# A graph layer on one core: counting woven into the first seven pairs' sums, twelve pairs of slots in place of eight

### What does this kernel compute?

```python
h = maximum(layernorm(x), 0)
hW = einsum('nd,tdf->tnf', h, W_edge) + b_edge[:, None, :]
msg = hW[etypes, src]
seg = dst * 16 + etypes
counts = segment_sum(ones, seg)
msg = msg / counts[seg][:, None]          # mean over edges of one type into one node
agg = segment_sum(msg, dst)
hN = einsum('nd,tdf->tnf', h, W_node) + b_node[:, None, :]
out = x + relu(hN[ntypes, arange(N)] + agg)
```

### What was edited?

- `SLOTS` 8 becomes 12, and with it the landing semaphores 16 become 24.
- The counting is no longer ahead of the sums. Two of its 14 batches run before each of the first seven pairs' sums, on TensorE and on VectorE. Its results go to other banks (`misc`, `out_ps`, both halves of `node_ps`), and its comparison table lies in `union_b`. TensorE waits for the last copies of the counts, and makes block 0's features, ahead of pair 7.
- VectorE adds the accumulators ahead of pair 7's one-hots, makes the table of present pairs one pair later and the inverse three pairs later.
- Block 0 is scaled at the fourth pair of the second group, not at the end of the first; its edge products and its finish move back accordingly.
- The first group (pairs 3 to 10) fetches no tile: pair 10's second tile is gathered, and fetch f serves group f + 1.

The diff with little context, shifted to the left:

```diff
--- before
+++ after
@@ -47,7 +47,7 @@
     AHEAD = 128
-    SLOTS = 8
+    SLOTS = 12
     TURN = 2 * SLOTS
@@ -135,8 +135,7 @@
-count_of = oh[:, :, :, :].rearrange("p o a c -> p (o a c)")[:, 0:WQ * 4 * CB].rearrange(
-    "p (n c) -> p n c", n=WQ)
+count_of = union_b[:, CN:CN + WQ * 2 * CB].bitcast(F16).rearrange("p (n c) -> p n c", n=WQ)
@@ -165,7 +164,12 @@
 node_ps = ps("node_ps", [P, K, P])
-out_ps = ps("out_ps", [P, P])
+out_ps = ps("out_ps", [P, 512])
+node_flat = node_ps[:, :, :].rearrange("p k n -> p (k n)")
+count_a = [misc[0:R, :], node_flat[0:R, 0:512]]
+count_v = [out_ps[0:R, :], node_flat[0:R, 512:1024]]
@@ -249,9 +253,12 @@
-def sp_load_row(sp, b, p):
-    sp.wait_ge(row_used, b + 1)
-    tile = 2 * (LATE + PPB * b + PPB - 1) + 1
+def fetch_pair(f):
+    return LATE + PPB * (f + 1) + PPB - 1
+def sp_load_row(sp, f, p):
+    sp.wait_ge(row_used, f + 1)
+    tile = 2 * fetch_pair(f) + 1
     sp.dma_start(src_row[:, p, :],
@@ -280,7 +287,7 @@
     act.wait_ge(fetch_mm, b + 2)
-    nc.scalar.activation(G[:, 2 * slot_of(LATE + PPB * b + PPB - 1) + 1, :], misc[:, 0:2 * D],
+    nc.scalar.activation(G[:, 2 * slot_of(fetch_pair(b)) + 1, :], misc[:, 0:2 * D],
                          ACT.Copy).then_inc(fetched, 1)
@@ -376,7 +383,7 @@
 def is_fetched(pair, a):
-    return a == 1 and pair != PAIRS - 1 and pair >= LATE and (pair - LATE) % PPB == PPB - 1
+    return a == 1 and pair != PAIRS - 1 and pair >= LATE + PPB and (pair - LATE) % PPB == PPB - 1
@@ -430,8 +437,9 @@
             for g in range(4):
-                if not (first and g < 2):
-                    sp_load_row(sp, 4 * i + g, g % 2)
+                f = 4 * i + g - 1
+                if f >= 2:
+                    sp_load_row(sp, f, f % 2)
                 sp_load_rc(sp, 4 * i + g, g % 2)
@@ -587,7 +595,7 @@
                     last = nc.scalar.activation(cnt_q[(q + v) % 2][:, bass.ds(at[v], WQ)],
-                                                acc[2 + q][0:R, v * WQ:(v + 1) * WQ], ACT.Copy)
+                                                count_a[q][:, v * WQ:(v + 1) * WQ], ACT.Copy)
                 last.then_inc(c_out, 1)
@@ -602,7 +610,8 @@
                 act_node(act, b + 1, (g + 1) % 2)
-                act_fetch(act, b)
+                if b >= 1:
+                    act_fetch(act, b - 1)
         body(0, True)
@@ -657,24 +666,19 @@
-        def count(i, first):
-            for q in range(2):
-                pe.wait_ge(c_oh, 2 * i + q + 1)
-                if not first:
-                    pe.wait_ge(c_out, 2 * i + q)
-                    pe.wait_ge(c_out_v, 2 * i + q)
-                for v in range(CB):
-                    for a in range(4):
-                        bank = acc[2 + q] if v < CA else acc[q]
-                        last = nc.tensor.matmul(bank[0:R, v * WQ:(v + 1) * WQ],
-                                                tcnt[:, q, :, 4 * v + a], ncnt[:, q, :, 4 * v + a],
-                                                start=(a == 0), stop=(a == 3))
-                last.then_inc(c_mm, 1)
-        count(0, True)
-        for i in range(1, CITERS):
-            count(i, False)
-        pe.wait_ge(w_in, 64)
+        def count(batch):
+            q = batch % 2
+            pe.wait_ge(c_oh, batch + 1)
+            if batch >= 2:
+                pe.wait_ge(c_out, batch)
+                pe.wait_ge(c_out_v, batch)
+            for v in range(CB):
+                bank = count_a[q] if v < CA else count_v[q]
+                for a in range(4):
+                    last = nc.tensor.matmul(bank[:, v * WQ:(v + 1) * WQ],
+                                            tcnt[:, q, :, 4 * v + a], ncnt[:, q, :, 4 * v + a],
+                                            start=(a == 0), stop=(a == 3))
+            last.then_inc(c_mm, 1)
@@ -692,31 +696,36 @@
             last.then_inc(pair_mm, 1)
-        pe.wait_ge(c_out_v, 2 * CITERS + 1)
         for j in range(LATE):
-            if j == 2:
-                pe.wait_ge(c_out, 2 * CITERS + 1)
+            count(2 * j)
+            count(2 * j + 1)
             sums(j, j, slot_of(j), (j - LATE) % 4, 0)
-        pe_node(pe, 0, 0)
+        pe.wait_ge(w_in, 64)
...
             for u in range(BODY):
-                if u % PPB == PPB - 1:
-                    pe.wait_ge(fetched, 4 * i + u // PPB + 2)
+                g, v = u // PPB, u % PPB
+                before = not (first and g == 0)
+                if v == PPB - 1 and before:
+                    pe.wait_ge(fetched, 4 * i + g + 1)
+                if first and LATE + u < CITERS:
+                    count(2 * (LATE + u))
+                    count(2 * (LATE + u) + 1)
+                if first and LATE + u == CITERS:
+                    pe.wait_ge(c_out, 2 * CITERS + 1)
+                    pe.wait_ge(c_out_v, 2 * CITERS + 1)
+                    pe_node(pe, 0, 0)
                 added = u if first else LATE + i * PER + (u - 3 if u >= 4 else u - 5)
...
                 sums(pair, (u + LATE) % 4, slot_of(pair), u % 4, added)
-                g, v = u // PPB, u % PPB
-                before = not (first and g == 0)
+                edges = (4, 5) if first and g == 1 else (2, 3)
                 if v == 0 and before:
                     pe_out_node(pe, 4 * i + g - 1, (g - 1) % 2)
-                if v == 2 and before:
-                    pe_out_edge(pe, 4 * i + g - 1, (g - 1) % 2, 0)
-                if v == 3 and before:
-                    pe_out_edge(pe, 4 * i + g - 1, (g - 1) % 2, 1)
-                if v in (4, 5, 6):
-                    pe_fetch(pe, 4 * i + g, v - 4)
+                if v in edges and before:
+                    pe_out_edge(pe, 4 * i + g - 1, (g - 1) % 2, edges.index(v))
+                if v in (4, 5, 6) and before:
+                    pe_fetch(pe, 4 * i + g - 1, v - 4)
                 if v == 6:
@@ -931,29 +940,25 @@
-        def count_out(q, at):
+        def count_out(batch, at):
+            q = batch % 2
             for v in range(CA, CB):
                 last = nc.vector.tensor_copy(cnt_q[(q + v) % 2][:, bass.ds(at[v - CA], WQ)],
-                                             acc[q][0:R, v * WQ:(v + 1) * WQ])
+                                             count_v[q][:, v * WQ:(v + 1) * WQ])
             last.then_inc(c_out_v, 1)
+        def count_step(batch):
+            at = windows(quad_i, batch * CB + CA, CB - CA, DVE)
+            dve.wait_ge(c_mm, batch + 2)
+            if batch + 2 < 2 * CITERS:
+                count_oh(batch + 2, batch % 2)
+            count_out(batch, at)
         dve.wait_ge(count_set, 1)
-        dve.wait_ge(cnt_zeroed, 2)
         count_oh(0, 0)
         count_oh(1, 1)
-        for i in range(1, CITERS):
-            for q in range(2):
-                at = windows(quad_i, (2 * i + q - 2) * CB + CA, CB - CA, DVE)
-                dve.wait_ge(c_mm, 2 * i + q)
-                count_oh(2 * i + q, q)
-                count_out(q, at)
-        for q in range(2):
-            batch = 2 * CITERS - 2 + q
-            at = windows(quad_i, batch * CB + CA, CB - CA, DVE)
-            dve.wait_ge(c_mm, batch + 2)
-            count_out(q, at)
+        dve.wait_ge(cnt_zeroed, 2)
@@ -971,28 +976,32 @@
         dve.wait_ge(seg_ready, 1)
-        dve.wait_ge(c_mm, 2 * CITERS + 1)
         onehot(1, seg[:, 0:2])
...
             ahead = j + LATE
+            count_step(2 * j)
+            count_step(2 * j + 1)
             onehot(j, seg[:, 2 * ahead:2 * ahead + 2])
...
-        dve.wait_ge(c_out, 2 * CITERS + 1)
-        dve.wait_ge(c_out_v, 2 * CITERS + 1)
-        dve.wait_ge(cnt_zeroed, 2)
-        nc.vector.tensor_tensor(cnt[:, 0:NB * P], cnt[:, 0:NB * P], cnt_q[1][:, 0:NB * P],
-                                ALU.add).then_inc(cnt_ready, 1)
-        dve.wait_ge(cnt_ready, 1)
-        nc.vector.tensor_scalar(bsel[0:R, :], cnt[:, 0:NB * P], 1.0, None, ALU.min).then_inc(ind_ready, 1)
-        dve.wait_ge(count_set, 2)
-        dve.wait_ge(cnt_moved, 32)
-        nc.vector.tensor_scalar(rc_w, rc_w, 1.0, H_SCALE, ALU.max, ALU.mult).then_inc(cvec, 1)
-        dve.wait_ge(cvec, 1)
-        nc.vector.reciprocal(rc_w, rc_w).then_inc(rc_ready, 1)
+        def counts_sum():
+            dve.wait_ge(c_out, 2 * CITERS + 1)
+            dve.wait_ge(c_out_v, 2 * CITERS + 1)
+            nc.vector.tensor_tensor(cnt[:, 0:NB * P], cnt[:, 0:NB * P], cnt_q[1][:, 0:NB * P],
+                                    ALU.add).then_inc(cnt_ready, 1)
+        def counts_present():
+            dve.wait_ge(cnt_ready, 1)
+            nc.vector.tensor_scalar(bsel[0:R, :], cnt[:, 0:NB * P], 1.0, None, ALU.min).then_inc(ind_ready, 1)
+        def counts_inverse():
+            dve.wait_ge(cnt_moved, 32)
+            nc.vector.tensor_scalar(rc_w, rc_w, 1.0, H_SCALE, ALU.max, ALU.mult).then_inc(cvec, 1)
+            dve.wait_ge(cvec, 1)
+            nc.vector.reciprocal(rc_w, rc_w).then_inc(rc_ready, 1)
@@ -1004,11 +1013,26 @@
+                if first and LATE + u < CITERS:
```

(22 more changed lines are left out.)

### What does the profiler show before the change?

One profiled execution on the slowest core, in us unless ns is written; L12 is line 12 of the kernel. 1 busy time (PEld: TensorE's weight loads), 2 busy tenths in 40 slices (PEclk: granted clock), 3 DMA queues, 4 the chain that ended last, 5 costly groups with the idle time before them and its releaser, 6 DMA issues.

```text
span 575.5 us, 9581 instructions
## 1 busy us (share of the span) xinstructions
PE 424.4 (74%) x3143; PEld 353.8 (61%) x3143; DVE 363.4 (63%) x913; ACT 172.7 (30%) x402; POOL 410.4 (71%) x384
## 2 busy tenths in 40 slices
PE   0249929796887697688669668869776967686797
PEld 0249817675676476567558557657664856575586
DVE  5965569846764665764665766557656657746743
ACT  1932433413312412421341242133224124303410
POOL 9075088877777777777777777777777777777750
PEclk9999978977987897888788989779878879977989
DMA  6461037423423423433442332333334234423320
GB/s 161 114 158 38 2 65 245 155 65 123 125 65 123 128 65 116 130 87 96 128 129 62 128 125 79 109 123 97 97 120 128 60 118 132 116 73 123 124 49 9
DMA packets 32496, 60.34 MB, mean 105 GB/s; under 512 B 7416, under 2 KB 22836, under 8 KB 29236
## 3 DMA queue, kind: packets, MB, share of 16 engines
q1 hardware_dynamic: 19372, 34.83, 18.5%
q0 software_dynamic: 11776, 24.14, 15.7%
q10 hardware_dynamic: 1296, 0.71, 0.5%
HBM read 56.01 MB, written 3.65 MB: 104 GB/s over the span
## 4 chain that ended last, share of the span: by engine, by line
PE 63%; issue 14%; DMA 13%; DVE 4%; POOL 3%; ACT 1%; SPq 1%; DVEq 0%; POOLq 0%; ACTq 0%
PE acc L690 19%; PE out_ps L337 18%; PE misc L276 11%; DMA G<-h_table,src_t 10%; PE acc L670 5%; PE out_ps L328 5%; POOL G L390 3%; PE node_ps L317 3%; DMA xs<-in_x_dram 2%; PE out_ps L330 1%; ACT union_a L540 1%; SPq L402 1%; PE misc L337 1%; DMA cnt_table<-union_b 1%; DVE union_b L987 1%
## 5 line engine op out<-in xcount | busy, mean ns | idle before, releaser
L390 POOL DMA_INDIRECT G<-h_table,src_t x368 | 396.9, 1078 | 146.1 <-issue 95.1
L690 PE MATMUL acc<-oh,G 128*128 128x384 f16 (+1 forms) x784 | 145.0, 317 | 114.9 <-issue 67.5
L970 DVE TENSOR_TENSOR S<-S,acc 128x384 f32 x196 | 108.2, 552 | 160.4 <-PE acc L690 159.9
L690 PEld LDWEIGHTS acc<-oh,G 128*128 128x128 f16 x784 | 76.9, 104 | 167.4 <-issue 96.7
L337 PE MATMUL out_ps<-w_all,union_a 128*128 128x128 f32 x768 | 124.5, 331 | 0.0
L337 PEld LDWEIGHTS out_ps<-w_all,union_a 128*128 128x128 f32 x768 | 120.8, 247 | 0.8
L961 DVE TENSOR_SCALAR oh<-iota,seg 128x224 f16<-128x224 f16 (+1 forms) x396 | 103.8, 314 | 10.8 <-issue 10.8
L283 ACT ACTIVATE G<-misc 128x256 f16<-128x256 f32 x24 | 9.2, 384 | 271.9 <-PE misc L276 271.9
L276 PE MATMUL misc<-hh,union_c 128*128 128x256 f16 x600 | 78.3, 275 | 0.0
L276 PEld LDWEIGHTS misc<-hh,union_c 128*128 128x128 f16 x600 | 59.0, 99 | 5.6
L309 ACT ACTIVATE S<-zcol 128x2048 f32<-128x2048 f32 x23 | 43.9, 1909 | 59.1 <-DVE union_a L353 59.1
(11 more groups left out here) (97 smaller groups left out, 171.5 us busy)
## 6 DMA issues: line engine op xcount, KB each, us to landing
union_b<-rc_table SPq DMA_DIRECT2D x25, 1024.0 KB, 4.8
G<-h_table,src_t POOLq DMA_INDIRECT x368, 2.6
h_table<-hh SPq DMA_DIRECT2D x5, 320.0 KB, 2.6
src_row<-in_src_dram SPq DMA_DIRECT2D x24, 64.0 KB, 3.0
out_dram<-os SPq DMA_DIRECT2D x24, 64.0 KB
xs<-in_x_dram SPq DMA_DIRECT2D x4, 320.0 KB, 5.2
w_all<-in_L_gnn_W_node_dram SPq DMA_DIRECT2D x1, 512.0 KB
xs<-in_x_dram SPq DMA_DIRECT2D x1, 256.0 KB
```

The source lines that it names most:

```text
L390: nc.gpsimd.indirect_dma_start(out=G[:, slot, :], out_offset=None, in_=h_table[:, :], in_offset=bass.IndirectOffsetOnAxis(ap=index, axis=0 ...
L690: last = nc.tensor.matmul(window[:, :, 0:w], G[:, 2 * g_slot + a, part * D:(part + 1) * D], oh[:, o, a, 0:R * w].rearrange("p (t n) -> p t ...
L970: nc.vector.tensor_tensor(span, span, acc[bank][:, 0:R * W].rearrange("p (t n) -> p t n", n=W), ALU.add).then_inc(s_add, 1)
```

### What were the times without the change?

| | |
|---|---|
| median of three runs | 578.05 us |
| the profiled execution | 577.35 us, its span 575.5 us, granted clock 0.881 |
| TensorE | 424.4 us busy (74%), 3143 matmuls |
| VectorE | 363.4 us (63%) |
| ScalarE | 172.7 us (30%) |
| GpSimd | 410.4 us (71%), 384 instructions, 368 of them gathers |
| DMA | 60.34 MB, mean 105 GB/s |

### Did it help?

Faster: a run takes 3.0% less time than it did.

The changed kernel took 563.02 us (median of four runs, 559.95 to 564.96) against 578.67 us (576.15 to 582.0): a ratio of 0.970, with a 95% interval of 0.965 to 0.975.

What follows compares the result with a forecast made beforehand. GpSimd's gathers were taken as the bound, with TensorE following. 577.35 - 18.34 (hole) + 1.25 (extra gather) + 2.0 (collisions) = 562.3 us; forecast's own range 557.5 to 566.2, overall range 558 to 568.

Steps and rivals of the forecast that it cites:

- The hole: GpSimd's 18.64 us wait for a slot between sixteenth and seventeenth gather would shrink to the usual gap: -18.34 us.
- The tile that is gathered: On GpSimd, the first group's odd tile becomes a gather instead of a fetch: +1.25 us.
- The collisions: Gathers slowed beside VectorE's work in the weave: +2.0 us, bounds +1.1 and +4.4; long operations taken as 0.
- the 0.098: Loss in us per gather in the weave, interpolated between two rows by VectorE's busy share, taken as 70%.
- The 563.8 us of that reading: Alternative total if counting's one-hots cost gathers nothing and the weave's 14 tensor_scalars cost up to 3.5 us.
- The weave's length: TensorE's first seven pairs with counting between: 5.2 us a pair, pair 6 summed at 73.6 us, 75.7 at the upper bound.
- The chain of the inverse: VectorE after the weave: inverse near 87.8 us, block 0's scaling ending 97.3; smallest slot margins 4 and 5 us.
- rival A: Slots still bind: weave or inverse chain 5 to 10 us late, GpSimd waits; 564 to 569 us, chance 0.11.
- The tail: From the last gather's end to the span's end: 18.2 us, expected unchanged, 0.
- B: Weave gathers collide at the dense rate or above, mean above 1.13 us: 566 to 570 us, chance 0.09.
- C: The weave runs in series, TensorE and VectorE waiting for each other, GpSimd standing 23 us: 585 us, chance 0.03.
- D: Gain not kept: TensorE sets the end or another release holds GpSimd; 575 to 578 us, chance 0.04.

Runs made afterwards that it cites:

- e2: The kernel before with twelve pairs of slots instead of eight, counting still ahead of all sums: 573.39 us, 0.990 of before.
- e3: The changed kernel with each block's scaling on VectorE as four instructions instead of one: 539.30 us, 0.930 of before.
- e5: The changed kernel with scaling in four, sum of counts in five, present-pairs table in four, fetch one-hot parts in two, fourteen pairs of slots: 527.46 us.
- e6: The changed kernel with each block's scaling on VectorE in two instructions instead of one: 544.62 us, 0.937 of before.
- e1: The changed kernel with eight pairs of slots instead of twelve, the weave kept: 573.73 us, 0.989 of before.
- e4: The changed kernel with counting's one-hots for one type and one node only from the third batch on, counts therefore wrong: 561.16 us, one run.
- e7: The kernel before with each block's scaling on VectorE in four instructions instead of one: 555.24 us, 0.959 of before.

### Why was the prediction right, point by point?

**The bound** was GpSimd, as read from the earlier trace rows. That is shown: shortening what it waits for (e2), shortening its own instructions (e3, e5, e6) and making it wait (e1) each moved the end.

**The hole**: -18.34 us worked out, and no wait above 0.3 us is left. Exact.

**The tile that is gathered**: one gather more, +1.25 us. Exact.

**The collisions** are the term that was too small: +2.0 us worked out, +4.6 measured in the profiled executions (402.4 - 396.9 us busy, less one gather of 0.94). By its parts, each gather counted with what it starts beside: the weave's 29 gathers lost 0.13 us each and not 0.098, 3.8 us, which less the 0.8 of before is +3.0; the counts' long operations held two gathers, 3.87 + 2.40, in place of one of 4.79, which is +0.5 us, inside the bounds; the gathers beside the 23 scalings of the groups lost 32.9 us where they had lost 31.2, +1.7; and with one fetch less those beside the fetches' one-hots lost 6.7 us where they had lost 7.4, -0.7. The last two were not in the sum. The loss beside the scalings is also what differs from run to run: I read 31 to 34 us in the profiled executions of the five kernels with the scaling in one piece (before, changed, e1, e2 and e4). With all this the terms give -18.3 + 1.25 + 4.6 = -12.5 us, the 12.4 us that lie between the two profiled executions; the medians lie 15.65 us apart, the prediction -15.1 between. That the sum came within 0.7 us of the median, while the changed kernel's own runs lie up to 5 us apart, is luck.

The way to the 0.098 was not right either. It went by VectorE's busy share, taken as 70%; the share was 62% (24.09 of 38.80 us), at which the same two rows give 0.075. What counts is not the share but whether a gather starts beside an operation that holds it, and how long that still runs (e3, e4).

The Trainium skill, "SBUF — State Buffer", section "Who interferes with whom", has the shared ports held for a whole VectorE instruction. The trace agrees: a gather that starts beside a scaling ends 0.81 to 0.83 us after the scaling does. The section also has it that a tensor_tensor doesn't keep GpSimd from writing descriptors, which it calls inferred, and, in a sentence that the prediction left out, that a VectorE instruction with two SBUF inputs contends with a GpSimd instruction that reads SBUF. The trace fits both: a gather takes its indices from `src_t` in SBUF, and a scaling holds it only where it starts, not once it runs. A tensor_scalar holds a running one too: in the earlier trace rows the gather of 73.68 us, which the sum held to 76.50 us, ends 0.13 us after the minimum that follows. That it is the reading of the indices that is held stays an inference, as no run here gathers without them. So the 24 and 26 us that e3 and e7 gained don't speak against the page; what fell is the prediction's reading of it, by which the counting's one-hots cost nothing. The 563.8 us of that reading are as near to the measured time as the sum; it is e4 that tells the two apart.

**The weave's length** was too short: 5.63 us a pair and not 5.2, as a woven sum takes 1.13 us and not 0.75. The upper bound had 1.07. Pair 6 came at 76.7 us, 3 us later than worked out.

**The chain of the inverse** was some 3 us too early at each step (the inverse ends at 90.5 us, worked out 87.8; the scaling at 100.7, worked out 97.3), pair 13 was summed near 95 us and not 89, and ScalarE, which I had called not late, held TensorE for 2.16 and 5.02 us with its node masks. It cost nothing, since GpSimd was later too: the smallest margin between a gather and the sum that frees its slot was 3.4 us, at pair 29, where I had worked out 4 and 5. With less luck in these two errors rival A would have come in; e3, e4 and e5 show it does when GpSimd gets faster.

**The tail** was the same 18.2 us. TensorE caught up by some 150 us, after three groups, and then waited for gathers again.

**The rivals.** A, B, C and D didn't happen (the weave's mean gather, 1.076 us, stayed under B's 1.13); e1 is what A would have been in full.

### What carries over to other kernels?

An engine that is 71% busy can be the bound all the same: take its waits one by one over the long stretch, and if each is only the gap that its instruction always has, then every us in which it stands anywhere is a us of the launch. A second look at why its instruction takes longer on average than at its shortest is then worth more than the next overlap: here cutting VectorE's scaling into four parts, with more work for VectorE, gave one and a half times what the weave and the slots gave. Slots and order go together: each alone gave 6 us, both 16.

### What was not expected of the hardware?

The granted clock of TensorE was 0.50, the lower of its two levels (1.2 GHz), through the changed kernel's weave, with TensorE busy for all of it (the first line of the stretches above); in the profiled execution of e5 the same stretch had 1.00 (2.4 GHz):

```profile
37.20:76.00 38.80, 38.80 (x419) 33.25 (x417) 24.18 (x80) 8.24 (x71) 29.96 (x30) 1.00 0.21 54
```

```profile
41.49 1.19 PE L699 MATMUL acc<-oh,G 128*128 128x384 f16 x4
42.62 1.74 PE L683 MATMUL misc<-union_c 128*16 128x44 f16 x20
```

The pace was the same, 418 and 419 matmuls in 38.80 us, and a woven sum takes 42.62 - 41.49 = 1.13 us here as it does there (42.83 - 41.70). TensorE came into the weave at the level that it kept: from 30 to 37.2 us, nearly idle, it had 0.50 in the changed kernel and 1.00 in e5. What set the clock in that stretch, and what a woven sum waits for, stays open.
